# Graph attention layers on one core: tile 3's mirrors behind the second block, and row maxima spread by one product of ones with diagonals

### Which function is being tuned?

```python
def layer(h, params):
    wl, b_l, ws, b_s, wr, b_r, g, beta = params
    u = jnp.einsum('bid,bjd->bij', h, h) / temper            # symmetric scores
    a = jax.nn.softmax(u, axis=-1)
    delta = a * adjacency_matrix
    attn = delta / (jnp.sum(delta, axis=-1, keepdims=True) + 1e-10)
    hl = h @ wl.T + b_l
    hs = h @ ws.T + b_s
    hr = h @ wr.T + b_r
    diag_a = jnp.diagonal(attn, axis1=1, axis2=2)
    ctx = jnp.einsum('bij,bjd->bid', attn * upper, hl) + diag_a[..., None] * hs \
        + jnp.einsum('bij,bjd->bid', attn * lower, hr)
    mean = ctx.mean(-1, keepdims=True)
    var = ctx.var(-1, keepdims=True)
    o = (ctx - mean) / jnp.sqrt(var + LN_EPS) * g + beta
    return (jax.nn.relu(o), None)
h = jnp.maximum(_layernorm(x, axis=-1), 0.0)
x = x + two_layers(h, adj)
```

### What was edited?

The mirrors of tile 3 move behind the second of three blocks of the first projection unit, in all 32 steps. In layer 1 the maxima are written in the rounded type; each is multiplied into a 128x128 diagonal (three tiles on GpSimd, the last on VectorE), and one product of a matrix of ones with the four diagonals takes the place of the four transposes. The scratch tile `e_sb` goes; its writers now write `et_lo` and `et_hi`.

```diff
+        max_diag = sb("max_diag", [P, TILES, P], F32R)
+        ones_r = sb("ones_r", [P, P], F32R)
...
                 def spread_max():
-                    pe.wait_ge(max_done, at(it, s, TILES, N_E))
+                    pe.wait_ge(max_on_diag, at(it, s, TILES - 1, N_MD))
+                    pe.wait_ge(last_max_on_diag, at(it, s, 1, N_M))
                     wait_bank("M")
-                    for t in range(TILES):
-                        done = pe.transpose(bank(it, s, "M")[:, t * P:(t + 1) * P],
-                                            neg_max[:, t:t + 1].to_broadcast([P, P]), ident[:, :])
-                    done.then_inc(m_ready, 1)
+                    pe.matmul(bank(it, s, "M")[:, :], ones_r[:, :],
+                              max_diag[:, :, :].rearrange("p t c -> p (t c)"),
+                              start=True, stop=True).then_inc(m_ready, 1)
...
                 project(0, 0, range(0, 1))
-                for t in MIRROR_ORDER:
+                for t in MIRROR_ORDER[:2]:
                     mirror(t)
-                project(0, 0, range(1, KB))
+                project(0, 0, range(1, 2))
+                mirror(MIRROR_ORDER[2])
+                project(0, 0, range(2, KB))
...
                 def row_sum(t):
-                    act.activation(e_sb[:, t, :], u_ps[t][:, :], ACT.Exp, bias=neg_max[:, t:t + 1],
+                    act.activation(et_hi[:, t, :], u_ps[t][:, :], ACT.Exp, bias=neg_max[:, t:t + 1].bitcast(F32),
...
                 def row_max(t):
-                    dve.tensor_scalar(e_sb[:, t, :], u_ps[t][:, :], -scale, None, ALU.mult, ALU.min,
+                    dve.tensor_scalar(et_lo[:, t, :], u_ps[t][:, :], -scale, None, ALU.mult, ALU.min,
                                       accum_out=neg_max[:, t:t + 1]).then_inc(max_done, 1)
+
+                def last_max_to_diagonal():
+                    t = ROW_ORDER[-1]
+                    dve.wait_ge(max_done, at(it, s, TILES, N_E))
+                    dve.tensor_scalar(max_diag[:, t, :], ident[:, :], neg_max[:, t:t + 1].bitcast(F32), None,
+                                      ALU.mult).then_inc(last_max_on_diag, 1)
...
                     for t in ROW_ORDER:
                         row_max(t)
+                    last_max_to_diagonal()
                     evacuate(0, 0)
...
+                def max_to_diagonal(t):
+                    pool.wait_ge(max_done, at(it, s, ROW_ORDER.index(t) + 1, N_E))
+                    pool.tensor_scalar(max_diag[:, t, :], ident[:, :], neg_max[:, t:t + 1].bitcast(F32), None,
+                                       ALU.mult).then_inc(max_on_diag, 1)
...
                 set_ones()
+                if s >= 2:
+                    for t in ROW_ORDER[:-1]:
+                        max_to_diagonal(t)
                 first_low(0)
```

More of the change, by code:

```diff
@@ L89, in build_digcn @@
     N_MC = (0, 0, 2, 2)
+    N_MD = (0, 0, 3, 3)
     N_Z = (4, 4, 0, 0)
@@ L113, in build_digcn @@
         dg = sb("dg", [P, 2, 2, 2, P], F32R)
-        e_sb = sb("e_sb", [P, TILES, n_rows])
         adj_sb = [sb(f"adj_{g}", [P, TILES, n_rows]) for g in "ab"]
@@ L130, in build_digcn @@
         beta_t = sb("beta_t", [P, KB])
-        neg_max = sb("neg_max", [P, TILES])
+        neg_max = sb("neg_max", [P, TILES], F32R)
+        max_diag = sb("max_diag", [P, TILES, P], F32R)
+        ones_r = sb("ones_r", [P, P], F32R)
         z_sum = sb("z_sum", [P, 2, TILES])
@@ L190, in build_digcn @@
         row_sum_done = sem("row_sum_done")
+        max_on_diag = sem("max_on_diag")
+        last_max_on_diag = sem("last_max_on_diag")
         m_ready = sem("m_ready")
@@ L278, in build_digcn @@
         chunks = [(layer, kb) for layer in range(layers) for kb in range(KB)]
-        w_stages = [flat(e_sb, 0, 3 * dim), flat(z, 0, 3 * dim)] + [flat(x_sb, 0, 3 * dim)] * (1 + KB)
+        w_stages = [proj[:, TILES - 1, 0:3 * dim], flat(z, 0, 3 * dim)] + [flat(x_sb, 0, 3 * dim)] * (1 + KB)
         block = ctx.enter_context(nc.Block())
@@ L386, in _ @@
                 pe.matmul(rot_ps[0][:, :], diag_junk[:, 0, :], flat(diag_junk, 0, n_rows), start=True, stop=True)
-            pe.wait_ge(consts, 8)
+            pe.wait_ge(consts, 9)
             pe.wait_ge(x_norm_dve_done, TILES - X_ACT)
@@ L1028, in _ @@
             pool.memset(hw_hi[:, :, :, dim:dim + 1].bitcast(F32), 1.0).then_inc(consts, 1)
+            pool.memset(ones_r[:, :].bitcast(F32), 1.0).then_inc(consts, 1)
             pool.memset(hw_hi[:, :, :, dim + 1:EXT].bitcast(F32), 0.0).then_inc(consts, 1)
```

### Where does the old version spend its time?

One profiled execution on the slowest core, in us unless ns is written; L12 is line 12 of the kernel. 1 busy time (PEld: TensorE's weight loads), 2 busy tenths in 40 slices (PEclk: granted clock), 3 DMA queues, 4 the chain that ended last, 5 costly groups with the idle time before them and its releaser, 6 DMA issues.

```text
span 1174.5 us, 16984 instructions
## 1 busy us (share of the span) xinstructions
PE 1161.3 (99%) x6161; PEld 1068.6 (91%) x6161; DVE 867.6 (74%) x2064; ACT 487.8 (42%) x985; POOL 545.9 (46%) x573
## 2 busy tenths in 40 slices
PE   8999999999999999999999999999999999999997
PEld 6999999999999999999999999999999999999996
DVE  6777976678766887758777587776877668775677
ACT  4346423364333543435434443344433453335432
POOL 3674353643535445344454345443454434643336
PEclk9999999999999999999999999999999999999998
DMA  7421312013121131211212112221222113110010
GB/s 246 160 57 63 117 54 81 19 54 117 54 82 35 38 117 55 82 37 54 101 54 81 36 63 91 61 75 36 86 68 81 55 37 111 43 54 1 1 54 28
DMA packets 43475, 80.46 MB, mean 69 GB/s; under 512 B 6912, under 2 KB 24832, under 8 KB 43392
## 3 DMA queue, kind: packets, MB, share of 16 engines
q1 hardware_dynamic: 43104, 78.98, 20.4%
q10 hardware_dynamic: 288, 0.39, 0.1%
HBM read 66.72 MB, written 12.64 MB: 68 GB/s over the span
## 4 chain that ended last, share of the span: by engine, by line
PE 97%; DVE 2%; issue 0%; ACT 0%; DMA 0%; POOL 0%; DVEq 0%
PE u_ps L379 17%; PE u_ps L381 17%; PE u_ps L380 17%; PE rot_ps L381 14%; PE rot_ps L380 14%; PE rot_ps L379 14%; PE u_ps L471 2%; PE rot_ps L478 2%; PE rot_ps L487 1%; DMA x_norm<-x_dram 0%; DVE xt_sb L759 0%; DVE proj L877 0%; DVE stats L883 0%; DVE z L857 0%; DVE op_lo L831 0%
## 5 line engine op out<-in xcount | busy, mean ns | idle before, releaser
L379 PE MATMUL rot_ps<-op_hi 128*128 128x384 f32 (+1 forms) x864 | 309.1, 358 | 0.0
L381 PE MATMUL rot_ps<-op_hi,op_lo 128*128 128x384 f32 (+1 forms) x864 | 305.8, 354 | 0.0
L380 PE MATMUL rot_ps<-op_lo,op_hi 128*128 128x384 f32 (+1 forms) x864 | 305.4, 353 | 0.0
L819 DVE TENSOR_TENSOR proj<-rot_ps,bias 128x384 f32<-128x384 f32 (+1 forms) x288 | 170.8, 598 | 84.5 <-PE rot_ps L381 84.5
L576 ACT ACTIVATE u_off<-u_ps 128x128 f32<-128x128 f32 (+1 forms) x128 | 42.3, 332 | 424.2 <-PE u_ps L381 424.2
L1051 POOL TENSOR_TENSOR hw_lo<-proj,hw_hi 128x384 fp32r<-128x384 f32 x64 | 65.2, 1018 | 283.0 <-ACT hw_hi L604 282.1
L1056 POOL TENSOR_TENSOR hw_lo<-proj,hw_hi 128x768 fp32r<-128x768 f32 x96 | 157.9, 1652 | 52.1 <-ACT hw_hi L610 52.1
L380 PEld LDWEIGHTS rot_ps<-op_lo,op_hi 128*128 128x128 f32 x864 | 162.4, 188 | 13.0
L379 PEld LDWEIGHTS rot_ps<-op_hi 128*128 128x128 f32 x864 | 162.3, 188 | 12.9
L381 PEld LDWEIGHTS rot_ps<-op_hi,op_lo 128*128 128x128 f32 x864 | 162.1, 188 | 11.4
L1068 POOL TENSOR_TENSOR dg<-et_hi,tri 128x256 fp32r<-128x256 f32 x128 | 95.6, 747 | 129.6 <-PE u_ps L381 129.5
(11 more groups left out here) (92 smaller groups left out, 2122.1 us busy)
## 6 DMA issues: line engine op xcount, KB each, us to landing
x<-x_dram SPq DMA_DIRECT2D x16, 768.0 KB, 4.5
out_dram<-z SPq DMA_DIRECT2D x64, 192.0 KB, 1.9
x_norm<-x_dram SPq DMA_DIRECT2D x15, 768.0 KB, 4.3
xt_sb<-x_t_dram SPq DMA_DIRECT2D x15, 768.0 KB, 4.6
adj_a<-adj_t_dram SPq DMA_DIRECT2D x8, 1024.0 KB, 5.2
adj_b<-adj_t_dram SPq DMA_DIRECT2D x8, 1024.0 KB, 5.1
x_norm<-rows_dram SPq DMA_DIRECT2D x15, 512.0 KB, 3.7
x<-w_t_dram SPq DMA_DIRECT2D x4, 576.0 KB, 6.3
```

What stands on the lines that cost most here:

```text
L379: pe.matmul(dst, a_hi, b_hi, start=first and m == 0, stop=False)
L380: pe.matmul(dst[:, 0:b_lo.shape[1]], a_hi, b_lo, start=False, stop=False)
L381: done = pe.matmul(dst, a_lo, b_hi, start=False, stop=last and m == n - 1)
L819: dve.tensor_tensor(blocks(proj[:, t, 0:W_COLS], which), blocks(bank(it, s, "P", t, k)[:, 0:count * P], slice(0, count)), blocks(bias[:, l ...
```

### How long did it take before?

| what | value |
|---|---|
| median of three runs | 1175.84 us |
| the profiled execution, and its span | 1176.23 us, 1174.5 us |
| granted TensorE clock, mean of the span | 0.997 |
| PE, PEld busy | 1161.3 us (99%), 1068.6 us (91%) |
| DVE, POOL, ACT busy | 867.6 us (74%), 545.9 us (46%), 487.8 us (42%) |
| chain that ended last, PE's share | 97% |
| mirrors, L471, 192 transposes, median of one | 272 ns |
| spread of the maxima, L487, 64 transposes, median of one | 272 ns |
| row maxima, L767, 64 operations, median of one, and of reading each result | 686 ns, 84 ns |

### What happened to the run time?

Faster: a run takes 0.55% less time than it did.

The changed kernel takes 1169.41 us (median of six runs, 1169.15 to 1169.62) against 1175.82 us before (six runs, 1175.69 to 1176.57): a ratio of 0.9945, 95% interval 0.9934 to 0.9955, or 6.4 us less. The span of the profiled execution fell from 1174.5 to 1167.9 us.

What follows compares the result with a forecast made beforehand. The prediction took TensorE to bound the kernel. Net 3.7 us from the mirrors plus 3.5 us from the spread, less 0.6 us for stalls, made 6.6 us, so 1169.2 us, range 1166.0 to 1173.6 us.

Steps and rivals of the forecast that it cites:

- four terms: Across the kernel: 5.3 us from the mirrors, 1.6 us against for breaks, 3.5 us from the spread, 0.6 us for stalls.
- TensorE bounds the kernel: Whole kernel: TensorE is busy 99% of the span, so only time taken out of its own queue counts.
- The mirrors' wait would be over one block later: Ahead of tile 3's mirrors: three products in between end TensorE's idle gaps, 5.3 us in 31 places.
- second break into transposes: First projection unit: transposes interrupt the rounded products again in each of 32 steps, 0.05 us each, 1.6 us in all.
- One 512-wide product costs 0.22 us less than four transposes: Layer-1 spread: one product costs 0.23 us against 0.45 us for the transposes, saving 3.5 us in 16 steps.
- VectorE's diagonal fits into the slack: Layer-1 spread: of 0.56 us slack the diagonal needs perhaps 0.3 us, TensorE comes 0.1 us earlier, about 0.15 us left.
- the 0.6 us set aside for stalls: Layer-1 spread: allowance taken off the gain for stalls from the new chain of diagonals, 0.6 us.
- GpSimd's three diagonals come in time: Ahead of the layer-1 spread: they follow earlier maxima and should be done before; no size given.
- The strongest way to end slower: Layer-1 spreads: late diagonals hold TensorE 0.7 us at each of 16, costing 11.2 us, giving 1179.8 us; slower by over 0.2%: 0.07.

### Why was the prediction right in its sum, and which steps were off?

The kernel became 6.4 us faster (1175.82 to 1169.41 us); 1169.2 us was forecast, in a range of 1166.0 to 1173.6 us. The main cause is a wait of TensorE that is gone: in 31 of 32 steps it stood before the mirrors of tile 3 (the last two of the six transposes that fill in symmetric scores) until VectorE had emptied that tile's bank. With only the mirrors moved the kernel took 1171.76 us against 1175.79 us before, 4.0 us less. The rest is the cheaper spread of the row maxima over all partitions, one product in place of four transposes: with only that the kernel took 1172.01 us, 3.8 us less. The two together give 6.4 us and not 7.8 us, mainly because the two together bring a wait for VectorE's diagonal that neither has alone. That the forecast came within 0.3 us is in part luck: its four terms were off by 0.2 to 1.6 us each, and this nearly cancels.

**TensorE bounds the kernel, and only its own queue counts.** Right. It is 99% busy after as before, and each change of a stretch of its timeline came out in the time: with the last diagonal on GpSimd 0.36 us more of standing at each of 16 spreads cost 5.7 us.

**The mirrors' wait would be over one block later, worth 5.3 us, less 1.6 us for a second break into transposes: 3.7 us.** A break is a change from rounded products to f32 transposes and back. The mechanism was right: with the mirrors moved, no idle time is left ahead of them. The two sizes were not, and they nearly cancel. The 5.3 us were idle time of the weight load; TensorE's products lost only 0.13 us of each 0.17 us, 4.0 us in all. A break into transposes costs nothing that shows: with all six mirrors in one run behind the second block, so without wait and without second break, the kernel took 1171.92 us, no less than the 1171.76 us with two breaks. No run shows the 0.05 us put on each break.

**One 512-wide product costs 0.22 us less than four transposes, 3.5 us in 16 steps.** Right as far as no wait comes in: from the last product ahead of the spread to the second behind it took 0.85 us with transposes and 0.64 us with the product of ones where it had nothing to wait for, so 0.21 us, 3.3 us in all.

**VectorE's diagonal fits into the slack, the 0.56 us between the last maximum and the spread before the change, with about 0.15 us left.** This step failed, at a price of 0.8 us, close to the 0.6 us set aside for stalls. The diagonal was out 0.32 us after the maximum (0.3 us was forecast), and 0.12 us before the product of ones began. But the slack was measured up to the start of that product. Its weights would load 0.17 us ahead of it, with the product ahead, and from the end of VectorE's diagonal to the load another 0.07 us pass in every step. So the load is 0.12 us late: in the step traced the diagonal is out at 526.78, the ones could have loaded at 526.73, and they load at 526.85. Their lead on the product shrinks from 0.17 to 0.05 us, and the stretch over the spread takes 0.69 instead of 0.64 us. With TensorE not waiting for that diagonal the stretch took 0.64 us and the kernel 1168.32 us. The weights are constant ones, and only the streamed diagonals are awaited; the load is held because the wait stands ahead of both. No run here loads the ones ahead of the wait. The Trainium skill, page "TensorE: Matmul & The Clock Gate", section "Architectural detail: the array is 16× 32×32, not 1× 128×128", says that TensorE's queue can pull weight loads ahead of products in flight; the trace agrees, with the ones loaded 0.17 us ahead of their product where nothing holds them and 0.05 us ahead behind this wait.

**Why the wait comes only with both parts.** The chain of maxima starts when VectorE has emptied tile 3's bank, and the mirrors' move doesn't make that earlier; it brings TensorE 0.13 us earlier to the spread. With the spread alone the load followed the diagonal by the same 0.07 us, but came at most 0.01 us late. By the traces the wait accounts for 0.8 us of the 1.4 us by which the two gains together fall short of their sum; by the medians it is 1.1 us (1169.41 against 1168.32 us without the wait). The other 0.3 to 0.6 us is not settled: runs of one kernel differ by up to 0.8 us (1171.6 to 1172.41 us with the mirrors moved alone), and outside the two stretches of TensorE's timeline that the change touches, the traces of all seven kernels differ by up to 0.7 us.

**GpSimd's three diagonals come in time.** Right: each is an identity multiplied by one tile's maxima, and the third ends 0.35 us before the product of ones begins, 0.18 us before its weights could have loaded. The strongest way to end slower was that diagonals come late, priced at 0.7 us for each of 16 spreads. It is real for the fourth: made by GpSimd behind its three, it ended 0.44 us after TensorE's last product ahead had begun; each spread took 0.36 us longer, and the kernel took 1175.09 us, all but 0.6 us of the gain given back. One diagonal takes GpSimd 605 ns and VectorE 285 ns in the changed kernel, 2.1 times as long. The Trainium skill, page "GPSIMD Engine Reference", section "3.1 Elementwise — side-by-side cycle accounting", has 1.96 times for an addition of 2048 elements; this much smaller multiplication is near it.

### What carries over to other kernels?

Here a wait ahead of a product of TensorE held its weight load too, though the weights were ready, and the awaited result had to be out 0.24 us ahead of the product that streams it: 0.17 us for the load's place, one product ahead, and 0.07 us from VectorE's end to the load. Measure slack up to there. A move that lets the bounding engine arrive earlier uses up the slack of every chain that does not come earlier with it, so two gains measured alone need not add up. Where a handover has little slack, the last link belongs on the faster engine: 0.3 us more in one diagonal cost nearly the whole gain here.

### What did the runs show of the hardware that was not expected?

Breaking from rounded products into f32 transposes and back a second time in a step shows no cost in the later steps: from the first product of the first projection unit to the 18th it took 3.639 us with two runs of mirrors and 3.644 us with one. The first step, which has no wait before the change, took 3.63 us with one run in three traces and 3.65 us with two in three of four. A late weight load cost TensorE less than its lateness: 0.05 us for the 0.12 us of the changed kernel's spread, 0.13 us for the gap of 0.17 us ahead of the mirrors before the change, and 0.41 us for the 0.49 us of the spread with all four diagonals on GpSimd.
